# Combine stage of a decoder layer: LEAD raised from 4 to 8, so that more chunks of the late shared expert precede the first group

## The diff under test

One constant: eight chunks stand in ScalarE's and VectorE's lists ahead of the loop over groups in place of four. In step g of the loop stand chunks LEAD + 2g and LEAD + 2g + 1, so the 24 chunks end in step 7 in place of step 9. The loads of the transposes of late groups 4 and 5 are issued in steps 5 and 7 of SyncE's loop in place of 7 and 9, and the low parts of late groups 2 to 5 stand in steps 0, 1, 3 and 5 of GpSimd's loop in place of 1, 3, 5 and 7.

```diff
--- before.py
+++ after.py
@@ -1717,7 +1717,7 @@
     R = 4
     LATE = NG - EARLY
     NC = LATE * FC
-    LEAD = 4
+    LEAD = 8
 
     def pair(name, shape, dt=F32):
         return [sb(f"{name}{n}", shape, dt) for n in range(2)]
```

## The program it belongs to

```python
def attn(x):
    q = softmax(x @ Wq.T + bq, axis=-1)
    k = softmax(x @ Wk.T + bk, axis=-2) * D**-0.5
    v = softmax(x @ Wv.T + bv, axis=-2)
    return (q @ k.T) @ v                  # per batch
def xattn(q, ctx):                        # kv = ctx.T @ ctx per batch
    return (q / sqrt(S)) @ ((ctx / sqrt(S)).T @ ctx)
def ffn(x):
    top_v, top_i = top_k(softmax(x @ gate_W.T), 2)      # 8 experts
    gates = zeros.at[rows, top_i].set(top_v)
    routed = sum_e gates[e] * ((silu(x @ w1_e[e]) * (x @ w3_e[e])) @ w2_e[e])
    shared = sum_n ((silu(x @ w1_s[n]) * (x @ w3_s[n])) @ w2_s[n]) / 8
    return 0.5 * shared + 0.5 * routed
x = layernorm(x + attn(x))                # x: (128, 64, 128) f32
x = layernorm(x + xattn(x, ctx_1024))     # ctx: (128, 64, 128)
x = layernorm(x + ffn(x))                 # F = 512; shared 8 x 64 wide
```

## Where the time went without the edit

| what | before |
|---|---|
| time, median of 3 runs | 727.58 us (726.7 to 727.73) |
| the profiled execution's own time | 726.9 us |
| its span | 725.2 us |
| TensorE matmul busy | 663.2 us (91%) |
| VectorE busy | 441.9 us (61%) |
| ScalarE busy | 482.9 us (67%) |
| GpSimd busy | 449.8 us (62%) |
| chain that ended last | TensorE 65%, VectorE 13%, ScalarE 7%, issue 6%, GpSimd 5%, DMA 3% |

### One profiled run, no edit

The page is one execution under the profiler, slowest core; times in us unless marked ns, Lnnn a source line. Parts: engine busy times, 40 slices in busy tenths (PEclk is TensorE's granted clock), DMA queues, the critical chain, the costliest instruction groups (busy, mean ns, idle before and its releaser), DMA issues.

```text
span 725.2 us, 16555 instructions
## 1 busy us (share of the span) xinstructions
PE 663.2 (91%) x5112; PEld 619.4 (85%) x5113; DVE 441.9 (61%) x1366; ACT 482.9 (67%) x1442; POOL 449.8 (62%) x471
## 2 busy tenths in 40 slices
PE   4799999987989998999999999999999999999840
PEld 2588888876778887999999999999999999988730
DVE  2689999986899989533333333333333333449895
ACT  4999999973369887555555565555556455546885
POOL 2488888887010126677777777777777777732322
PEclk9999999999999999999999999999999999999985
DMA  8467655563211245755555455555555555354573
GB/s 223 139 202 237 187 178 171 169 195 113 88 35 54 83 124 202 244 168 153 157 168 164 144 163 167 156 150 169 165 146 159 168 158 149 106 152 136 163 215 87
DMA packets 98194, 112.55 MB, mean 155 GB/s; under 512 B 11283, under 2 KB 73627, under 8 KB 98139
## 3 DMA queue, kind: packets, MB, share of 16 engines
q1 hardware_dynamic: 88752, 93.28, 42.5%
q0 software_dynamic: 9088, 18.63, 9.2%
q10 hardware_dynamic: 298, 0.01, 0.0%
HBM read 85.80 MB, written 26.08 MB: 154 GB/s over the span
## 4 chain that ended last, share of the span: by engine, by line
PE 65%; DVE 13%; ACT 7%; issue 6%; POOL 5%; DMA 3%; DVEq 0%; SPq 0%; POOLq 0%; ACTq 0%
PE bank L1576 16%; PE bank L1538 9%; PE bank L1539 9%; PE bank L1540 9%; PE bank L555 4%; POOL y_rows L1478 3%; PE bank L1163 3%; PE bank L550 2%; ACT ev L716 2%; PE bank L1530 2%; PE bank L1152 2%; PE bank L1153 2%; DVE xg L1887 2%; PE bank L1154 2%; PE bank L580 1%
## 5 line engine op out<-in xcount | busy, mean ns | idle before, releaser
L1670 DVE TENSOR_TENSOR s_hT<-s_sg,bank 128x512 f32<-128x512 f32 x142 | 97.7, 688 | 218.8 <-PE bank L1540 180.1
L1538 PE MATMUL bank<-e_x_hi,e_w_hi 128*128 128x256 f32 x568 | 172.4, 304 | 0.0
L1470 POOL DMA_INDIRECT xg<-x_rows,src_tab x142 | 139.1, 979 | 48.2 <-issue 36.0
L1478 POOL DMA_INDIRECT y_rows<-e_y,dst_tab x142 | 139.9, 985 | 43.3 <-issue 40.8
L1540 PE MATMUL bank<-e_x_hi,e_w_lo 128*128 128x256 f32 x568 | 160.8, 283 | 0.0
L1539 PE MATMUL bank<-e_x_lo,e_w_hi 128*128 128x256 f32 x568 | 160.7, 283 | 0.0
L1576 PE MATMUL bank<-w,s_hT 128*128 x1136 | 138.3, 275 | 0.0
L1576 PEld LDWEIGHTS bank<-w,s_hT 128*128 128x128 f32 x1136 | 133.1, 192 | 0.0
L1539 PEld LDWEIGHTS bank<-e_x_lo,e_w_hi 128*128 128x128 f32 x568 | 109.2, 192 | 0.0
L1618 ACT ACTIVATE e_y<-bank 128x256 f32<-128x256 f32 x71 | 27.2, 384 | 123.1 <-PE bank L1576 95.7
L1538 PEld LDWEIGHTS bank<-e_x_hi,e_w_hi 128*128 128x128 f32 x568 | 108.8, 192 | 0.0
(11 more groups left out here) (172 smaller groups left out, 1469.0 us busy)
## 6 DMA issues: line engine op xcount, KB each, us to landing
e_w_lo<-w_lo_rows SPq DMA_DIRECT2D x68, 512.0 KB
yk<-y_rows SPq DMA_DIRECT2D x16, 512.0 KB, 4.5
xT_in<-in_xT_dram SPq DMA_DIRECT2D x16, 256.0 KB, 3.1
x_res<-in_x_dram SPq DMA_DIRECT2D x16, 256.0 KB, 3.3
w_all<-in_L_ffn_w_e_dram SPq DMA_DIRECT2D x16, 256.0 KB, 3.7
c_in<-in_ctx_dram SPq DMA_DIRECT2D x16, 256.0 KB, 2.9
cT_in<-in_ctxT_dram SPq DMA_DIRECT2D x16, 256.0 KB, 3.1
x_rows<-x SPq DMA_DIRECT2D x16, 256.0 KB, 2.4
```

The costliest lines, as they stand in the source:

```text
L1470: nc.gpsimd.indirect_dma_start(xg[b % XR][:, t, :], None, x2_rows, bass.IndirectOffsetOnAxis(src_tab[:, i:i + 1], 0)).then_inc(gathered[b ...
L1478: nc.gpsimd.indirect_dma_start(y_rows, bass.IndirectOffsetOnAxis(dst_tab[:, n:n + 1], 0), y[b % R][:, t, :], None).then_inc(scattered[b % ...
L1538: nc.tensor.matmul(at, w_hi[r % WR][:, w], x_hi[r % R][:, :], start=True, stop=False)
L1670: nc.vector.tensor_tensor(hT[par][:, half * HC:(half + 1) * HC, :].rearrange("p c n -> p (c n)"), sg[half][:, :], bank[2 + half][:, :], AL ...
```

## Forecast, written ahead of the run

VectorE was taken to carry the end, so its start on group 0 and remaining work and waits count: 6.2 - 2.4 - 0.8 = +3.0 us, so 730.6 us, range 728.2 to 732.4 us; chance of slower 0.74.

## On the chip

Run time went up by 0.55%.

The kernel became slower: 730.98 us (median of 9 runs, 730.01 to 734.94) against 727.4 us for the kernel before (10 runs beside it); the ratio is 1.0055, with a 95% interval of 1.004 to 1.007. The profiled execution took 729.63 us, with a span of 727.9 us, against 726.9 and 725.2 us.

The account below looks back on a forecast made before the run.

Parts of the forecast that it names:

- The gating of group 0 moves behind silu(8), +6.2 us: On ScalarE, group 0's gating waits until about 653.8 us, moving VectorE's first second product from 648.87 to about 655.1: +6.2 us.
- Four products leave VectorE's remaining work at 0.60 us each, -2.4 us: On VectorE, four late products no longer remain after group 0 begins, at 0.60 us start to start: -2.4 us.
- Waits of VectorE, -0.8 us together: On VectorE, a 1.1 us stall around chunk 12 goes and the late group 5 load costs 0.3 more: -0.8 us.
- behind the load of late group 5: ScalarE's 2.88 us wait for this transpose load stays and costs VectorE an estimated 0.3 us more.
- the reading of the 2.22 us second product: On VectorE, 2.22 instead of 1.14 us was a 1.1 us stall around chunk 12, gone once its low part precedes the root.
- The strongest way to the other side: both loads land in time and the 2.88 us wait goes: Transpose loads issued two steps earlier land before ScalarE needs them: -2.9 us, 727.7 us, no change; chance of no change 0.19.

## Looking back

### Why the prediction was right

(A late chunk is one of the 24 pieces of the shared expert left to this stage: matmuls on TensorE, silu on ScalarE, the product hidden on VectorE. A group is 512 tokens; its steps are gate on ScalarE, then second, total, statistics and shift on VectorE, with a small root on GpSimd. A late group's transpose is loaded and split into a high part by ScalarE and a low part by a subtract on GpSimd before its chunks can start.) The prediction was 730.6 us, slower by 3.0; measured were 730.98, slower by 3.6 (2.9 to 5.1 by the interval of the ratio), and 3.27 us in the stage itself, in the profiled executions. The main cause of the loss: four more silus stand in ScalarE's list ahead of the first gating, they can't run before TensorE delivers their chunks, one every 2.29 us, and so VectorE, which sets the end of this stage, began group 0 at 17.52 us after the first late chunk in place of 11.33. With the low-part matmuls of the first eight chunks left out, and all lists otherwise as in the changed kernel, VectorE began 6.16 us and ended 6.18 us earlier, and the kernel took 725.18 us; with the same matmuls left out and four chunks ahead it took 729.95.

Step by step:

- "The gating of group 0 moves behind silu(8), +6.2 us": right; 6.19 us in the trace. No chunk of the first nine came sooner, as TensorE's list doesn't know the constant: chunk 8 starts 14.75 us after the first in both kernels.
- "Four products leave VectorE's remaining work at 0.60 us each, -2.4 us": right. The pitch in the changed kernel is 0.60 us as well (667.86 to 668.46), and four hiddens stand ahead of the first group that stood behind it, in time in which VectorE otherwise waited.
- "Waits of VectorE, -0.8 us together": -0.48 us, with parts other than foreseen (6.19 - 2.40 - 0.48 makes 3.31 us, and the stage took 3.27 more; the rest is rounding of the starts). Read from start to start of VectorE's instructions:

| wait or stretch of VectorE from second(0) on | before, us | after, us | forecast of the difference | measured |
|---|---|---|---|---|
| waits for TensorE's pace in the steps of groups 0, 1 and 2 | 0 | 0.22 + 0.43 + 0.43 | none | +1.08 |
| total(0) beside a GpSimd subtract | 0.56 | 0.48 | none | -0.08 |
| second(3), 2.2 us long | 1.09 | 1.11 | -1.1 | +0.02 |
| behind the load of late group 4, and second(5) | 0.43 + 0.57 + 0.60 | 0 | none | -1.60 |
| behind the load of late group 5 | 1.28 + 0.57 | 1.38 + 0.57 | +0.3 | +0.10 |
| sum | 5.10 | 4.62 | -0.8 | -0.48 |

- The step that failed is the reading of the 2.22 us second product. It was taken for a stall around chunk 12 that would go when its low part came earlier. That low part did come earlier, TensorE's idle time before chunk 12 (1.38 us, at 663.06 us before) did go, and the product still took 2.24 us. It was stretched by GpSimd's own subtract running at the same time. Before, the two met like this (VectorE's second product, GpSimd's root and its low part, L1949):

```profile
661.20 2.22 DVE L1887 SCALAR_TENSOR_TENSOR xg<-yk,gates,xg 128x128 f32<-128x128 f32 x4
...
660.77 1.01 POOL L1954 TENSOR_TENSOR f_rs<-f_ve,minus_half 128x4 f32<-128x4 f32 x1 [3.77 <-DVE f_ve L1915]
661.75 1.26 POOL L1949 TENSOR_TENSOR s_x_lo<-s_x2T,s_x_hi 128x512 fp32r<-128x512 f32 x1
```

In the changed kernel the low part of the next late group took the same place relative to the root that releases it, and met second(3) again. With that subtract moved ahead of the root (the kernel took 730.95 us in a single run), second(3) took 1.14 us. The Trainium skill, page "SBUF — State Buffer", section "Who interferes with whom", says that a VectorE instruction with two SBUF inputs contends with a GpSimd instruction that reads SBUF; the traces agree: second and total, which have two such inputs, grew (2.24 for 1.14 us, 0.99 to 1.23 for 0.68), and hidden, which has one of its two in PSUM, kept its 0.69 us beside the subtract at 679.1 us.

- "The strongest way to the other side: both loads land in time and the 2.88 us wait goes": half of it happened. The load of late group 4 nearly did (ScalarE waited 0.28 us in place of 1.49), which is the -1.60 of the table; that of group 5 stayed, 2.46 for 2.88 us. Issued two steps earlier it took only 0.93 us off the stage, and the kernel took 729.88 us: VectorE won the 1.95 us behind the load and lost 1.1 to a second product that then ran against GpSimd. Even all 1.95 us would not have undone the 3.27.

That the waits came within 0.3 us of their forecast was luck: the stretch that stayed (1.12 us above its forecast) and the unforeseen pace in the first steps (+1.08) stood against the load of late group 4 (-1.60), a shorter total (-0.08) and the load of late group 5 (0.20 below its forecast). The first two terms, 6.2 and 2.4 us, were sized from their true cause. With six chunks ahead the stage was 1.36 us longer, not 0.2: there the second product of group 1, too, stood behind TensorE, at 17.52 us after the first chunk. The pace holds back every group until VectorE's own work lies behind TensorE's, not the first group alone.

### What to carry to other kernels

Work moved ahead of a loop in an engine's list doesn't come sooner if its producer keeps its pace: look where the producer delivers the last moved piece, and charge the bottleneck engine with the delay of everything behind it, less the moved work it now does in idle time (here 6.2 - 2.4 us). Of the numbers ahead that were measured, four gave the shortest stage; six made it 1.36 us longer (its time, 728.62 us, is not told apart from no change) and eight 3.27. With four, TensorE's delivery would have let VectorE begin group 2 at 17.5 us after the first late chunk, 1.4 us before VectorE came to it, so VectorE stayed busy with its own work. And before an instruction of twice its usual length is read as a wait, see what the other engines do in the same microsecond.

### What the runs showed of the hardware

VectorE's second product of four parts took 1.14 us alone and 2.2 us beside a GpSimd subtract of 1.28 us in SBUF; the total took 0.68 us alone and 0.99 to 1.23 beside it; hidden, with one input in PSUM, kept 0.69. The small root on GpSimd (128x4, 1.01 us) left a second product beside it at 1.14 us. In one execution TensorE's granted clock stood at 0.50 over 4 us behind an idle time of 4.30 us, and was back at 1.00 in the stretch from 664 us on, TensorE having been busy all the time from 660. In that kernel, with four chunks ahead, TensorE's first eight chunks had been made shorter while ScalarE still stood before the load of group 0's rows, and it was slower (729.95 us), not faster.
